# Shared PSUM banks in attention, early loads for the expert and output stages, and a moved weight split

## The diff under test

In attention a fill of the ring can share a bank with a recent fill of the same kind and head parity (scores with scores, maxima with maxima), if both fit in 512 columns; the readers wait for the last fill of their bank. The diagonal maxima come in another order. The turned context is copied out by ScalarE, VectorE takes the inverses of the sums, and GpSimd multiplies. The weights of the first four experts are loaded during the last batch of dispatch, into the logits buffer of the batch before. The last slot stores are divided between two queues. The first e1, context and x tiles of combine are loaded in the experts' stage. The output weights are split into high and low parts in the first stage by VectorE; in combine the first experts' output is split by ScalarE and VectorE instead of GpSimd. The diff, cut to its core:

```diff
+NPRE = 4
...
-                    elif i >= 6:
+                    elif i == 2 or i >= 6:
                         nc.vector.tensor_copy(dest, src).then_inc(high, 1)
-                        dve.wait_ge(high, i - 5)
+                        dve.wait_ge(high, max(1, i - 4))
                         k, h = divmod(i - 6, 2)
-                        nc.vector.tensor_tensor(w["seTl"][:, k, h * 512:(h + 1) * 512], src, dest.bitcast(F32),
-                                                ALU.subtract).then_inc(kept, 1)
+                        low = (w["wol"][:, :, :].rearrange("p k n -> p (k n)") if i == 2 else
+                               w["seTl"][:, k, h * 512:(h + 1) * 512])
+                        nc.vector.tensor_tensor(low, src, dest.bitcast(F32), ALU.subtract).then_inc(kept, 1)
...
-        diag = [(c, h, t, c) for t in (3, 0, 2, 1) for h in heads]
-        if rg == 0:
-            diag = diag[len(diag) // 2:] + diag[:len(diag) // 2]
+        diag = [(c, h, t, c) for h in heads for t in (1, 3, 2, 0)]
...
-    M_LAG = 2
+    M_LAG = 3
...
-    FIRST_LOADS = {0: 1, 16: 2, 56: 3}
+    FIRST_LOADS = {-6: 1, 6: 2, 46: 3}
...
+    def width(e):
+        if e[0] == "s":
+            return CH - unit(e[1])[3]
+        if e[0] == "x":
+            c, h, t, j = MAXES[e[1] % NM]
+            return CH if j < c else (t + 1) * P
+        return P if e[0] == "m" else CH
+    def place(fills):
+        held = [[] for _ in range(NBANK)]
+        where, before, mates, part, taken = {}, {}, {}, [], 0
+        for n, e in enumerate(fills):
+            need = width(e)
+            half = e[0], {"s": lambda: (e[1], e[2] % NRG), "x": lambda: MAXES[e[1] % NM][1] % NRG}.get(e[0], lambda: n)()
+            part = [p for p in part if n - p[2] <= NEAR]
+            spot = next((p for p in part if p[3] == half and CH - p[1] >= need), None)
+            if spot is None:
+                spot = [taken % NBANK, 0, n, half]
+                part = [p for p in part if p[0] != spot[0]] + [spot]
+                taken += 1
+                before[e], held[spot[0]] = held[spot[0]], []
+            where[e] = spot[0], spot[1]
+            held[spot[0]].append(e)
+            mates[e] = held[spot[0]]
+            spot[1] += need
+        return where, before, {e: m[-1] for e, m in mates.items()}
+    NEAR = 4
     fills = [e for s in ALL_STEPS for e in program(s) if e[0] != "a"]
-    bank_of = {e: n % NBANK for n, e in enumerate(fills)}
-    before = {e: fills[n - NBANK] for n, e in enumerate(fills) if n >= NBANK}
+    where, before, last_mate = place(fills)
     turn = {e: n for n, e in enumerate(e for e in fills if e[0] != "s")}
+    dve_turn = {e: n for n, e in enumerate(e for e in fills if e[0] in "xm")}
...
-            if e in before:
-                kind = before[e][0]
-                if kind == "s":
-                    _, n, h = before[e]
-                    pe.wait_ge(exp_done, GS * n + h + 1)
-                else:
-                    pe.wait_ge(mb_used, turn[before[e]] + 1)
+            exps = [GS * x[1] + x[2] + 1 for x in before.get(e, ()) if x[0] == "s"]
+            rest = [dve_turn[x] + 1 for x in before.get(e, ()) if x[0] in "xm"]
+            kept = [x[1] * CPB + x[2] + 1 for x in before.get(e, ()) if x[0] == "c"]
+            if exps:
+                pe.wait_ge(exp_done, max(exps))
+            if kept:
+                pe.wait_ge(cc_ready, max(kept))
+            if rest:
+                pe.wait_ge(mb_used, max(rest))
+        def spot(e, rows=slice(0, P)):
+            bank, col = where[e]
+            return ring[rows, bank, col:col + width(e)]
...
+                    for bg, c in c_events(s, C_LAG + 1):
+                        m = bg * CPB + c
+                        pool.wait_ge(rz_ready, m + 1)
+                        if bg >= 1:
+                            pool.wait_ge(c_out[c], 16 * bg)
+                        nc.gpsimd.tensor_tensor(cn[:, c].rearrange("p t (h d) -> p t h d", h=GS),
+                                                cc[:, c % 2, :, :, 0:HD],
+                                                rz[:, c % 2].unsqueeze(3).to_broadcast([P, TPC, GS, HD]),
+                                                ALU.mult).then_inc(cn_ready, 1)
...
+                def keep(s):
+                    for bg, c in c_events(s, C_LAG):
+                        m = bg * CPB + c
+                        act.wait_ge(mb_ready, turn["c", bg, c] + 1)
+                        if m >= 2:
+                            act.wait_ge(cn_ready, m - 1)
+                        nc.scalar.copy(cc[:, c % 2], spot(("c", bg, c)).rearrange("p (t h w) -> p t h w", t=TPC, h=GS)
+                                       [:, :, :, 0:HD + 1]).then_inc(cc_ready, 1)
...
-                            act.wait_ge(sT_ready, GS * s + h + 1)
-                            nc.scalar.activation(pr[:, s % NPR, h, off:CH], ring[:, bank_of["s", s, h], off:CH],
+                            act.wait_ge(sT_ready, GS * s + last_mate["s", s, h][2] + 1)
+                            nc.scalar.activation(pr[:, s % NPR, h, off:CH], spot(("s", s, h)),
                                                  ACT.Exp, scale=float(HD) ** -0.5).then_inc(exp_done, 1)
+                            if h == 1:
+                                keep(s)
...
+                def inverse_sums(s):
+                    for bg, c in c_events(s, C_LAG + 1):
+                        m = bg * CPB + c
+                        dve.wait_ge(cc_ready, m + 1)
+                        if m >= 2:
+                            dve.wait_ge(cn_ready, m - 1)
+                        nc.vector.reciprocal(rz[:, c % 2], cc[:, c % 2, :, :, HD]).then_inc(rz_ready, 1)
...
-                        else:
-                            _, bg, c = e
-                            ct = ring[:, bank, :].rearrange("p (t h w) -> p t h w", t=TPC, h=GS)
-                            dve.wait_ge(mb_ready, n + 1)
-                            dve.wait_ge(mb_used, n)
-                            nc.vector.reciprocal(rz[:, :, :], ct[:, :, :, HD]).then_inc(rz_ready, 1)
-                            dve.wait_ge(rz_ready, bg * CPB + c + 1)
-                            if bg >= 1:
-                                dve.wait_ge(c_out[c], 16 * bg)
-                            nc.vector.tensor_tensor(cn[:, c].rearrange("p t (h d) -> p t h d", h=GS),
-                                                    ct[:, :, :, 0:HD],
-                                                    rz[:, :, :].unsqueeze(3).to_broadcast([P, TPC, GS, HD]),
-                                                    ALU.mult).then_inc(mb_used, 1)
...
+                    if ph == ("P", B - 2, 1):
+                        sp.wait_ge(d_free, 2 * TPB * (B - 1))
+                        for e in range(NPRE):
+                            for dst, src in zip(pre["weights"](e), (io["Wg"][e], io["Wu"][e], io["Wd"][e])):
+                                sp.dma_start(dst, src).then_inc(pre["in"][e], 16)
+                sp.wait_ge(s_out, 16 * DK * HB * (2 * B - 1))
+                for q in range(HB):
+                    sp.wait_ge(slT_kept, DK * (HB * (2 * B - 1) + q) + 1)
+                    sp.dma_start(scr["slot_out"][B - 1, HB + q, 0],
+                                 slT[:, q, 0, :].rearrange("p (e j) -> p e j", e=2)).then_inc(s_out, 16)
...
+                    act.wait_ge(slT_kept, DK * (HB * (2 * B - 1) + q) + 2)
+                    act.dma_start(scr["slot_out"][B - 1, HB + q, 1],
+                                  slT[:, q, 1, :].rearrange("p (e j) -> p e j", e=2)).then_inc(s_out, 16)
...
-                    pe.wait_ge(gu_in[q], 16 * NGU * (e // NB + 1))
+                    pe.wait_ge(sl_in[q], 16 * (e // NB + 1))
+                    if e < NPRE:
+                        pe.wait_ge(pre["in"][e], 16 * 3)
+                    else:
+                        pe.wait_ge(gu_in[q], 16 * 2 * ((e - NPRE) // NB + 1))
...
+    def load_first(sp):
+        for t in range(NB):
+            sp.dma_start(com["e1"][:, t], scr["e1"][0, t]).then_inc(com["in"][t], 16)
+            sp.dma_start(com["c"][:, t], scr["ctx_in"][0, t]).then_inc(com["in"][t], 16)
+            sp.dma_start(com["x"][:, t], io["x_tile"][0, t]).then_inc(com["x_in"][t], 16)
...
-                act.wait_ge(turned, NB + 1)
...
+                act.wait_ge(eo_in[0], 16)
+                nc.scalar.copy(eoh[:, 0], eo[:, 0]).then_inc(first_high, 1)
...
+                dve.wait_ge(first_high, 1)
+                nc.vector.tensor_tensor(eol[:, 0], eo[:, 0], eoh[:, 0].bitcast(F32), ALU.subtract).then_inc(first_split, 1)
...
-                nc.gpsimd.tensor_copy(woh[:], w["woT"][:]).then_inc(wo_high, 1)
-                pool.wait_ge(wo_high, 1)
-                nc.gpsimd.tensor_tensor(wol[:], w["woT"][:], woh[:].bitcast(F32), ALU.subtract).then_inc(wo_split, 1)
...
-                pe.wait_ge(wo_split, 1)
...
+            lg = b.sb("lg", [P, TPB, NS])
+            flat = lg[:].rearrange("p t n -> p (t n)")
+            size = DK * F
```

(111 more changed lines are left out.)

104 lines of the change are left out of this document (51 added, 53 removed).

## The program it belongs to

```python
xn = layernorm(x)                                # 4 x 2048 x 256
# attention: 16 heads of 16, 4 key/value heads, causal
att = softmax(where(causal, -inf, q @ k.T / 4))
a = (att @ v).reshape(b, s, 256) @ wo.T
# soft mixture of experts: 16 experts x 64 slots, F = 512
y, se = layernorm(xn) * g + b, layernorm(slot_embeds) * g2 + b2
logits = einsum('bnd,esd->bnes', y, se)
dispatch, combine = softmax(logits, over n), softmax(logits, over e and s)
slots = einsum('bnd,bnes->besd', y, dispatch)
eout = (gelu(slots @ Wg + bg) * (slots @ Wu + bu)) @ Wd + bd
out = x + a + combine @ eout
```

## Baseline

| what | value |
|---|---|
| median of the runs | 2852.3 us |
| profiled execution, its time | 2859.1 us |
| its span in the trace | 2857.4 us |
| busy in the span: PE, DVE, ACT, POOL | 2641.5, 2106.9, 1605.1, 382.9 us |
| exponentials of attention (ACT, L665), 2560 | 1173.8 us |
| maxima of attention (DVE, L692, L698), 1536 and 1024 | 960.7 and 465.9 us |
| slot products of dispatch (PE, L1075), 8 phases | 226.6 us, so 28.3 us a phase |
| granted clock, mean | 0.963 |

### One profiled run, no edit

The page is one execution under the profiler, slowest core; times in us unless marked ns, Lnnn a source line. Parts: engine busy times, 40 slices in busy tenths (PEclk is TensorE's granted clock), DMA queues, the critical chain, the costliest instruction groups (busy, mean ns, idle before and its releaser), DMA issues. The chain is left out here.

```text
span 2857.4 us, 48019 instructions
## 1 busy us (share of the span) xinstructions
PE 2641.5 (92%) x16291; PEld 1580.7 (55%) x16291; DVE 2106.9 (74%) x5086; ACT 1605.1 (56%) x3282; POOL 382.9 (13%) x520
## 2 busy tenths in 40 slices
PE   4776999999999999999999999989989989969999
PEld 2443444444444444444444444447778868869999
DVE  6878787999999999899999989838465522226665
ACT  1440676777777777777777777766364431112221
POOL 1224110111111011111101111114130100030000
PEclk9985799999999999999999999999999999989999
DMA  3995333330332133023203000025344337656554
GB/s 118 311 309 66 47 44 43 44 44 11 41 44 32 18 44 44 14 37 44 37 13 44 8 7 7 7 100 206 109 165 140 103 102 252 199 167 191 193 193 152
DMA packets 200057, 268.13 MB, mean 94 GB/s; under 512 B 67076, under 2 KB 147080, under 8 KB 198312
## 3 DMA queue, kind: packets, MB, share of 16 engines
q1 hardware_dynamic: 179080, 245.56, 34.6%
q10 hardware_dynamic: 20768, 19.93, 2.2%
HBM read 163.55 MB, written 100.70 MB: 92 GB/s over the span
## 5 line engine op out<-in xcount | busy, mean ns | idle before, releaser
L665 ACT ACTIVATE att_pr<-att_ring 128x512 f32<-128x512 f32 (+3 forms) x2560 | 1173.8, 548 | 468.2 <-PE att_ring L742 461.1
L692 DVE TENSOR_REDUCE att_mx<-att_ring 128x1 f32<-128x512 f32 x1536 | 960.7, 682 | 82.2 <-PE att_ring L755 80.2
L755 PE MATMUL att_ring<-att_ks,att_qs 48*128 48x512 f32 (+3 forms) x2560 | 891.2, 441 | 59.5 <-DMA att_v<-v_rows 33.9
L742 PE MATMUL att_ring<-att_qs,att_ks 64*128 64x512 f32 (+3 forms) x2560 | 784.8, 411 | 15.2 <-DMA att_qs<-att_mrow 10.5
L742 PEld LDWEIGHTS att_ring<-att_qs,att_ks 64*128 64x128 f32 x2560 | 416.6, 188 | 559.6 <-DVE att_mx L692 249.1
L781 PE MATMUL att_acc<-att_pr,att_v 128*32 128x512 f32 (+3 forms) x5120 | 608.9, 548 | 4.2 <-issue 2.0
L755 PEld LDWEIGHTS att_ring<-att_ks,att_qs 48*128 48x128 f32 x2560 | 421.5, 191 | 251.2 <-ACT att_pr L665 145.9
L698 DVE CUSTOM_DVE_ANT_0 att_junk<-att_ring,w_causal 128x512 bf16<-128x512 f32 (+3 forms) x1024 | 465.9, 487 | 70.8 <-PE att_ring L755 51.9
L642 POOL TENSOR_SCALAR_AFFINE_SELECT att_pr<-att_pr 128x512 f32<-128x512 f32 x256 | 163.0, 637 | 1200.4 <-ACT att_pr L665 1200.4
L1075 PE MATMUL dis_ps<-dis_y,dis_lg 128*128 128x257 f32 x1024 | 226.6, 382 | 10.4 <-DMA dis_y<-y_rows 5.6
L1075 PEld LDWEIGHTS dis_ps<-dis_y,dis_lg 128*128 128x128 f32 x1024 | 194.7, 191 | 40.4 <-DMA dis_y<-y_rows 6.8
(11 more groups left out here) (134 smaller groups left out, 2851.1 us busy)
## 6 DMA issues: line engine op xcount, KB each, us to landing
slot_exps<-dis_e SPq DMA_DIRECT2D x64, 512.0 KB, 2.8
com_e<-slot_exps SPq DMA_DIRECT2D x64, 512.0 KB, 3.5
att_qs<-q_parts SPq DMA_DIRECT2D x96, 256.0 KB, 10.2
q_parts<-proj_part SPq DMA_DIRECT2D x32, 512.0 KB, 4.1
dis_y<-y_rows SPq DMA_DIRECT2D x32, 512.0 KB, 3.8
att_ks<-k_parts SPq DMA_DIRECT2D x96, 128.0 KB, 11.1
y_rows<-proj_y SPq DMA_DIRECT2D x16, 512.0 KB, 4.5
y_cols<-proj_yT SPq DMA_DIRECT2D x16, 512.0 KB, 5.2
```

What stands on the lines that cost most here:

```text
L665: nc.scalar.activation(pr[:, s % NPR, h, off:CH], ring[:, bank_of["s", s, h], off:CH], ACT.Exp, scale=float(HD) ** -0.5).then_inc(exp_done, 1)
L692: nc.vector.tensor_reduce(dst, ring[:, bank, :], AX.X, ALU.max).then_inc(mb_used, 1)
L742: nc.tensor.matmul(ring[:, bank_of[e], off:CH], ks[r, g, kb * P:(kb + 1) * P], qs[r, g, c, hf * CH + off:(hf + 1) * CH], start=True, stop= ...
L755: nc.tensor.matmul(ring[:, bank_of[e], 0:wd], qs[r, g, c, q0:q0 + P], ks[r, g, j * CH:j * CH + wd], start=True, stop=True).then_inc(mb_rea ...
```

## Forecast, written ahead of the run

No engine is full in attention, but VectorE is nearest and its emptying of the seven banks holds TensorE back. Terms -21 - 11 - 9 + 8 = -33, forecast as -32: 2820 us, 8 times in 10 between 2792 and 2844.

## Timing with the edit

Run time went down by 1.6%.

The changed kernel takes 2804.45 us, the median of 4 runs (2801.48 to 2812.59), beside 2852.36 us before: a ratio of 0.9839, 95% interval 0.9811 to 0.9867.

A forecast was written before the change was run, and what follows sets the result against it.

The forecast's parts named there:

- -21 us in attention: Attention: 1.3% of about 1,592 us saved, most of VectorE's 8.5 us per 500 or regained waits; bounds 0 and -50.
- -12 at the edges between the stages: Outside attention: -11 into the experts, -9 into combine, +8 for the y load's wait and the first-stage split.
- Bank sharing bites little: Attention: fills share only within four fills and 512 columns, mostly narrow diagonal score blocks and the first chunk's maxima.
- VectorE's multiply taken off: Attention: context product leaves VectorE, 8.5 us per 500; ScalarE empties that bank, GpSimd takes the chain's tail.
- The wait for early weights in front of the third y load: Dispatch, last batch: 6.3 MB of weights ahead in SyncE's queue, 20 us against 14 us covered by two chunks: +7.
- -9 for the weights: Into the experts: the 12.4 us wait for the first expert weights shrinks to a wait for slots, -9 us.
- -2 for the divided stores: End of dispatch: dividing the last slot stores gives -2 us.
- Into combine -9: Into combine: the 18.4 us output weights' split wait goes, but TensorE waits for the first experts' output: -9 us.
- The split in the first stage: First stage: splitting the output weights there adds 1 us.
- The way to the slower side: Attention: shared-bank readers wait for the last fill; 2% lost, +32 us, 12 kept at edges: 2872 us; slower, chance 0.07.

## Afterwards

### Why the prediction was right in its total and wrong in its terms

The change made the kernel 1.61% faster, 0.9839 with an interval of 0.9811 to 0.9867: 2852.36 to 2804.45 us. The forecast was 2820 us, from -21 in attention and -12 at the edges between the stages. Measured, attention brought about -42 us and the edges -4. The range of 2792 to 2844 us was wide enough to hold both errors, but the agreement is in part luck: attention gave twice its term and the edges a third of theirs, so that the errors partly cancel. The -21 us were taken mostly from work off VectorE, which gave at most some 5.

**The main cause: two small things in attention's order of work, early loads and shared banks.** With the loads of the second to fourth key/value heads put back to their old steps, the changed kernel took 2831.7 us, ratio 0.9912 instead of 0.9839: 21 us. With bank sharing alone taken out it took 2825.89 us, ratio 0.9905: 19 us. With the attention of before as a whole it took 2847.94 us, ratio 0.9985: 42 us. The two account for about 40 of the 42 us; by the intervals each of these differences is good to some 10 us. The traces agree: the late loads lengthened the first two groups of 40 steps (one group is one key/value head of one batch) from 199.4 to 221.1 us together, and a median later group took 98.96 us without sharing and 97.53 with it.

**Early loads, missed.** The prediction did not price the shift of the loads at all. Before, the row maxima of two chunks (transfers of 8 KB) were issued on the same queue right behind a head's keys, queries and values, and TensorE waited 5.4 and 5.1 us. Its granted clock then stood at 0.50 in the window of 350 to 360 us and 0.63 in 460 to 470 us. TensorE's waits at 280 to 640 us in the kernel before (total, times, longest):

```profile
PE att_ring L742 <- DMA att_qs<-att_mrow: 10.5, 2, 5.4
```

and two windows of it (start:end, length, busy and count of PE, PEld, DVE, ACT, POOL, granted clock, DMA share, GB/s):

```profile
350.00:360.00 10.00, 6.59 (x34) 3.33 (x34) 3.85 (x12) 4.13 (x8) 0.00 (x0) 0.50 0.19 27
...
460.00:470.00 10.00, 5.50 (x28) 3.28 (x32) 3.85 (x12) 4.04 (x8) 0.00 (x0) 0.63 0.30 35
```

The 10.5 us was all that a list of waits showed; the first two groups were 22.8 us longer than two later ones. Over 310 to 560 us the mean granted clock was 0.94 before and 0.98 after, which by an estimate from these means is 15 and 5 us of full-speed time lost, so the slower clock weighed about as much as the waits. The loads moved alone, on the attention of before, gained 0.48%, 14 us. In the changed kernel, which turns the row maxima a step later, they are worth 21: with late loads the waits there were 22.4 us. The Trainium skill, "TensorE: Matmul & The Clock Gate", section "HAM oscillation — how this bites in real kernels", describes waits for DMA that put TensorE back to its slower clock; this trace agrees.

**"Bank sharing bites little", wrong.** That few fills share was right (185 of 5248, 3.5%), the conclusion was not. The reading that fits, argued and not isolated, is this. In the ring of seven banks TensorE's next score often waits for a bank that VectorE has still to empty. A shared score takes no bank. What was measured: in one group looked at step by step, four of the seven steps with a shared score were 0.29 to 0.44 us shorter, and steps without any share kept their length but for two, which were 0.18 us longer. A group of 40 steps took 97.53 us with sharing and 98.96 us without. Sharing over five fills instead of four, 309 fills in place of 185, gave only another 0.13%, within the measurement. What bounds it from there on was not isolated.

**VectorE's multiply taken off, the term that the -21 us mostly rested on, wrong in size.** With the context divided on VectorE again the kernel took 2808.63 us, ratio 0.9837, by the ratios the same as with the full change. The later groups say 97.87 us instead of 97.53, some 5 us in all. VectorE's 458.7 busy us in 500 were read as what holds TensorE back. But TensorE and VectorE wait for each other in turn: without the multiply VectorE idled 25.5 us in 500 before its 512-wide maxima, with it 16.8 us, and the steps passed were nearly the same (816 and 817 score products). One stretch did gain: at the turn of a group the interval fell from 10.48 to 9.95 us. The other intervals became irregular (19.1 to 20.2 us for the 8 steps that had taken 19.3), which took part of it back; why is open.

**The edges, right in mechanism, over-sized.** The whole of them was -12 us forecast and 0.15% measured, 4 us (1 to 8 by the interval). The terms, from the two profiled executions:

- The wait for early weights in front of the third y load was forecast at +7, though the 20 and 14 us that it was worked out from differ by 6. It is 8.8 us, and dispatch as a whole is 10.0 us longer. Four experts' weights, 6.3 MB, went at up to 372 GB/s, where 314 had been estimated; the y load landed 10.7 us after its issue.
- Into the experts' stage, -9 for the weights and -2 for the divided stores were forecast. The gap fell from 15.2 to 9.9 us, -5.3, because the wait for the slots is still 7.0 us.
- Into combine -9 was forecast, and the gap fell from 27.8 to 19.9 us, -7.9: 5.7 and 7.9 us of new waits stand in place of the 18.4.
- The split in the first stage was forecast at +1. Attention starts at 235.3 us instead of 235.4: nothing.
- Not forecast: the combining products themselves take 301.3 us instead of 304.6, and the experts' 167.6 instead of 167.0.

**The way to the slower side** was that readers wait for a bank's last fill and VectorE loses 2%. Sharing instead shortened the steps. The Trainium skill, "PSUM — Partial Sum Buffer", section "PSUM bank collisions raise a hardware error", gives the reason why readers must wait, that two engines may not be in the same partitions of one bank at once; no run here shows that. What the runs show is the sum of both effects: the sharing gained 19 us.

What stays open: without sharing a later group still takes 98.96 us instead of 99.47 before, some 7 us in all, from the order of the diagonal maxima, the later turn of the maxima and the multiply taken off VectorE together; order and turn were not run apart.

### What to carry to other kernels

Price a small transfer that the next product needs by what stands ahead of it in its queue, and count the slower clock behind the wait beside the wait. Where a ring of buffers is one short of the fills of a step, look at the one turn that waits for the slow reader; a few fills that need no buffer there can be worth more than taking work off that reader. Two engines that wait for each other in turn can both look nearly full, and the busier of them need not be the pace: test it by putting the work back, and read the trace beside the total.

### What the runs showed of the hardware

In one place a wait of 1.5 us was followed by the slower clock. After the change TensorE waited once between 402 and 412 us, for the row maxima, and these windows follow (columns as before):

```profile
406.00:408.00 2.00, 1.41 (x16) 0.68 (x16) 1.83 (x7) 0.89 (x4) 0.48 (x1) 1.00 1.43 257
408.00:410.00 2.00, 1.05 (x7) 0.67 (x7) 0.93 (x2) 0.46 (x1) 0.15 (x1) 1.00 0.93 102
410.00:412.00 2.00, 1.97 (x10) 0.42 (x9) 2.00 (x4) 1.61 (x4) 0.00 (x0) 0.57 1.13 141
412.00:416.00 4.00, 4.00 (x22) 2.08 (x20) 2.28 (x7) 2.37 (x5) 0.17 (x1) 0.50 0.99 116
416.00:420.00 4.00, 4.00 (x18) 1.51 (x18) 2.71 (x5) 2.35 (x5) 0.47 (x1) 0.50 1.03 122
```

The clock is at 1.00 through the wait, then at 0.50, 1.2 of 2.4 GHz, for about 10 us although TensorE shows no gap. With the context divided on VectorE the same place had no such wait, the clock stayed at 1.00 from 400 to 430 us, and the second group took 97.9 instead of 102.0 us. Also, the DMA engines reached 372 GB/s in one window of 10 us, while a head's loads in attention ran at 98 to 141 GB/s with the engines about as full, 0.87 to 1.13 in the windows shown.
